# Attention maxima computed from two row halves of TensorE, with 24 loads a step in place of 12

### What does this kernel compute?

```python
q, k, v = (heads(x @ W + b) for W, b in ((Wq, bq), (Wk, bk), (Wv, bv)))   # (B, 16, 512, 16)
scores = einsum("bhqd,bhkd->bhqk", q, k) / sqrt(16)
scores = where(allowed, scores, -inf)         # layer 0: top 64 keys; layer 3: causal; layer 1: all
out = einsum("bhqk,bhkd->bhqd", softmax(scores, -1), v)
out = out.transpose(0, 2, 1, 3).reshape(B, T, C) @ Wo + bo
```

### Which lines change?

The maxima are taken from four of the six products instead of six (high-high, high-middle, middle-high, middle-middle), so from 64 rows. Even heads have these in rows 0 to 63, odd heads in rows 64 to 127; the other two products and the shift rows of the odd heads move to the lower half. `rows` now does the heads of a tile in one group, behind the first `columns` of the tile; an odd head writes to the other bank of its slot. A group of two slots waits for both before its first matmul. Since even and odd heads lie in different partitions, each of the 12 loads of a step becomes two of half the size. The shift is needed in rows 96 to 127 (even) and 0 to 31 (odd), so the transposed maxima have 128 rows, and the copies that spread them and the selectors are two each.

```diff
-            slots = [(0, 0), (0, 1), (1, 0), (0, 2), (2, 0), (1, 1)]
+            slots = [(0, 0), (0, 1), (1, 0), (1, 1), (0, 2), (2, 0)]
...
+        def row_place(x, t, j):
+            W = max_width(t)
+            per_slot = min(GH, 2 * heads_per_bank(W))
+            return row_bank(row["max", x.n, t, j // per_slot]) + j % 2, j % per_slot // 2 * W
+        def slot_rows(odd, slot):
+            return D * slot + (0 if not odd else 64 if slot < 4 else -32)
+        def shift_rows(odd):
+            return slice(0, 32) if odd else slice(96, P)
+        def heads_of(v, odd):
+            return v.rearrange("p (h u n) -> p h u n", u=2, n=T)[:, :, odd]
...
                     for dst, q, m in ((qs, 0, a_), (ks, 1, b_)):
-                        part = scratch[x.b, m, q, x.g * GH * D:(x.g + 1) * GH * D]
-                        sp.dma_start(copy_rows(dst[x.g][D * slot:D * slot + D, :], T),
-                                     part.rearrange("(h d) n -> d h n", d=D)).then_inc(ld[x.g], 16)
+                        part = scratch[x.b, m, q, x.g * GH * D:(x.g + 1) * GH * D].rearrange("(h u d) n -> u d h n", u=2, d=D)
+                        for odd in range(2):
+                            r = slot_rows(odd, slot)
+                            sp.dma_start(heads_of(dst[x.g][r:r + D, :], odd), part[odd]).then_inc(ld[x.g], 16)
...
-            def rows(x, t, j):
+            def rows(x, t):
                 W = max_width(t)
                 per_slot = min(GH, 2 * heads_per_bank(W))
-                u = row["max", x.n, t, j // per_slot]
-                first = row_slot(u) if j % per_slot == 0 else row_bank(u)
-                bank = first + j % per_slot // heads_per_bank(W)
-                o = j % heads_per_bank(W) * W
                 fold = sparse and t == 0
-                mm = nc.tensor.matmul(s.ps[:, bank, o:o + W], qs[x.g][0:R, j * T + t * P:j * T + (t + 1) * P],
-                                      ks[x.g][0:R, j * T:j * T + W], start=True, stop=not causal and not fold)
...
+                for part in range(GH // per_slot):
+                    row_slot(row["max", x.n, t, part])
+                shared = per_slot == GH and (causal or fold)
+                for heads in ((0, 1), (2, 3)) if shared else ((0, 1, 2, 3),):
+                    last = {}
+                    for j in heads:
+                        bank, o = row_place(x, t, j)
+                        r = slice(64, P) if j % 2 else slice(0, 64)
+                        last[j] = nc.tensor.matmul(s.ps[:, bank, o:o + W], qs[x.g][r, j * T + t * P:j * T + (t + 1) * P],
+                                                   ks[x.g][r, j * T:j * T + W], start=True, stop=not causal and not fold)
+                    for j in heads:
...
+                        if (j + 1) % per_slot == 0:
+                            last[j].then_inc(s["sc"], 1)
...
             def maxima_to_rows(x):
...
-                    mm = nc.tensor.matmul(s.ps[96:P, bank, t * P:(t + 1) * P], mt[x.par][:, t * 32:(t + 1) * 32],
+                    mm = nc.tensor.matmul(s.ps[:, bank, t * P:(t + 1) * P], mt[x.par][:, t * P:(t + 1) * P],
                                           c.identb[:, :], start=True, stop=True)
...
                         columns(x_, kt, j)
-                        rows_ahead(n, kt, j)
+                        if j == 0:
+                            rows_ahead(n, kt)
...
-                nc.scalar.copy(mrow[x.par][96:P, :], s.ps[96:P, bank, :]).then_inc(s["ex"], 1)
+                nc.scalar.copy(mrow[x.par], s.ps[:, bank, :]).then_inc(s["ex"], 1)
...
-                nc.gpsimd.tensor_copy(copy_rows(qs[x.g][96:P, :], T),
-                                      mrow[x.par][96:P, None, :].to_broadcast([32, GH, T])).then_inc(s["rp"], 1)
+                for odd in range(2):
+                    r = shift_rows(odd)
+                    one = nc.gpsimd.tensor_copy(heads_of(qs[x.g][r, :], odd),
+                                                mrow[x.par][r, None, :].to_broadcast([32, GH // 2, T]))
+                    if odd == 0:
+                        ch.link(one)
+                one.then_inc(s["rp"], 1)
```

More of the change, by code:

```diff
@@ L408, in attention @@
             ("qs", NG * GH * T, BF16), ("ks_", NG * GH * T, BF16), ("pt", 2 * GH * T, F32), ("selb", GH, BF16),
-            ("nmf", 2 * NT, F32), ("mtb", 2 * TPB * 32, BF16), ("mrow", 2 * T, BF16),
+            ("nmf", 2 * NT, F32), ("mtb", 2 * TPB * P, BF16), ("mrow", 2 * T, BF16),
             ("vsb", 2 * TPB * GH * 32, F32), ("osb", T, F32), ("rden", TPB * GH, F32)]
@@ L425, in attention @@
         nm = [s["nmf"][:, i * NT:(i + 1) * NT] for i in range(2)]
-        mt = [s["mtb"][:, i * TPB * 32:(i + 1) * TPB * 32] for i in range(2)]
+        mt = [s["mtb"][:, i * TPB * P:(i + 1) * TPB * P] for i in range(2)]
         mrow = [s["mrow"][:, i * T:(i + 1) * T] for i in range(2)]
@@ L633, in last_output @@
                         mm.then_inc(s["sc"], 1)
-            def rows(x, t, j):
+            def rows(x, t):
                 W = max_width(t)
                 per_slot = min(GH, 2 * heads_per_bank(W))
-                u = row["max", x.n, t, j // per_slot]
-                first = row_slot(u) if j % per_slot == 0 else row_bank(u)
-                bank = first + j % per_slot // heads_per_bank(W)
-                o = j % heads_per_bank(W) * W
                 fold = sparse and t == 0
-                mm = nc.tensor.matmul(s.ps[:, bank, o:o + W], qs[x.g][0:R, j * T + t * P:j * T + (t + 1) * P],
-                                      ks[x.g][0:R, j * T:j * T + W], start=True, stop=not causal and not fold)
[L646 to L652, removed]
+                for part in range(GH // per_slot):
[9 more added lines that the diff above has]
+                    for j in heads:
+                        bank, o = row_place(x, t, j)
+                        if causal:
+                            last[j] = nc.tensor.matmul(s.ps[:, bank, o + t * P:o + W], c.identb[:, :], c.causal[:, :],
+                                                       start=False, stop=True)
+                        if fold:
+                            last[j] = nc.tensor.matmul(s.ps[:, bank, o:o + P], c.fold[:, :], c.lnm[:, 0:P], start=False,
+                                                       stop=True)
+                        if (j + 1) % per_slot == 0:
+                            last[j].then_inc(s["sc"], 1)
@@ L728, in between_tiles, with rows_ahead @@
                     key_row(b + 2)
-            def rows_ahead(n, kt, j):
+            def rows_ahead(n, kt):
                 x, t = step((TPB * n + kt + LEAD) // TPB), (kt + LEAD) % TPB
                 if x is not None:
-                    if t == 0 and j == 0:
-                        pe.wait_ge(ld[x.g], 192 * x.b + 192)
-                    rows(x, t, j)
+                    if t == 0:
+                        pe.wait_ge(ld[x.g], 384 * x.b + 384)
+                    rows(x, t)
             x_transposes(0, 0)
@@ L758, in _ @@
             for rho in range(LEAD):
-                for j in range(GH):
-                    rows_ahead(0, rho - LEAD, j)
+                rows_ahead(0, rho - LEAD)
                 if rho == TPB:
@@ L946, in maxima @@
                 W = max_width(t)
-                per_bank_ = heads_per_bank(W)
-                n_ = min(GH, 2 * per_bank_)
+                n_ = min(GH, 2 * heads_per_bank(W))
                 bank = wait_slot(row["max", x.n, t, part])
@@ L953, in maxima @@
                         m = maskb[x.bp][:, t * T:t * T + W]
-                        o = jj % per_bank_ * W
-                        scores = s.ps[:, bank + jj // per_bank_, o:o + W]
+                        place, o = row_place(x, t, n_ * part + jj)
+                        scores = s.ps[:, place, o:o + W]
                         one = nc.vector.tensor_tensor_reduce(scores, scores, m, 1.0, -3e38, ALU.add, ALU.max,
@@ L959, in maxima @@
                     return
[L960 to L966, removed]
+                to = nm[x.par][:, first:first + n_]
+                scores = s.ps[:, bank:bank + 2, 0:n_ // 2 * W]
+                if n_ > 2:
+                    to = to.rearrange("p (b a) -> p b a", a=2)
+                    scores = scores.rearrange("p a (b w) -> p b a w", w=W)
+                nc.vector.tensor_reduce(to, scores, AX.X, ALU.max).then_inc(s["mx"], 1)
             def split(x):
-                parts = mt[x.par].rearrange("p (t c) -> p t c", t=TPB)
-                whole = nm[x.par].rearrange("p (t j) -> p t j", t=TPB)
+                parts = mt[x.par].rearrange("p (t u c) -> p t u c", t=TPB, c=32)[:, :, 0:4:3]
+                whole = nm[x.par].rearrange("p (t j) -> p t j", t=TPB)[:, :, None, :].to_broadcast([P, TPB, 2, GH])
                 dve.wait_ge(s["mx"], row["max", x.n, TPB - 1, 1] + 1)
@@ L975, in split @@
                     dve.wait_ge(s["st"], col["shift", x.n - 2] + 1)
-                ch.link(nc.vector.tensor_copy(parts[:, :, 0:GH], whole))
```

(20 more changed lines are left out.)

### What does the profiler show before the change?

How to read it: one execution, slowest core, us unless ns; L and a number is a source line. 1 busy time by engine, 2 the same in 40 slices (tenths; PEclk the granted TensorE clock), 3 DMA queues, 4 the chain that set the end, 5 groups by cost and what they waited for, 6 DMA issues and landing times. The chain is left out here.

```text
span 2136.9 us, 24507 instructions
## 1 busy us (share of the span) xinstructions
PE 1824.9 (85%) x8480; PEld 1009.9 (47%) x8548; DVE 1450.6 (68%) x2814; ACT 858.8 (40%) x1496; POOL 269.0 (13%) x349
## 2 busy tenths in 40 slices
PE   7779989795388999969999988878868998899797
PEld 6534545442362333334455565556634554444365
DVE  5377787546958777659875466778766665499725
ACT  1245445358616666631121124411145556522332
POOL 3001112100001111111000000000003445200200
PEclk9889999898698999979999999999989999999899
DMA  6143121000014222300000010000024232000000
GB/s 220 37 95 77 38 74 46 1 0 0 10 52 103 73 68 59 102 16 0 1 1 1 0 45 1 20 1 0 1 83 97 59 89 80 1 0 0 0 10 30
DMA packets 88861, 85.02 MB, mean 40 GB/s; under 512 B 13717, under 2 KB 83875, under 8 KB 88484
## 3 DMA queue, kind: packets, MB, share of 16 engines
q1 hardware_dynamic: 88740, 83.46, 14.2%
HBM read 62.44 MB, written 20.97 MB: 39 GB/s over the span
## 5 line engine op out<-in xcount | busy, mean ns | idle before, releaser
L1233 ACT ACTIVATE a_pt<-a_ps 128x512 f32<-128x512 f32 (+1 forms) x608 | 327.2, 579 | 270.5 <-PE a_ps L661 132.7
L966 DVE TENSOR_REDUCE a_nmf<-a_ps 128x2 f32<-128x1024 f32 (+2 forms) x224 | 253.7, 1145 | 83.0 <-PE a_ps L644 41.5
L644 PE MATMUL a_ps<-a_ks_,a_qs 96*128 96x512 bf16 (+3 forms) x768 | 255.3, 345 | 44.6 <-DVE a_nmf L966 12.1
L661 PE MATMUL a_ps<-a_qs,a_ks_ 128*128 128x512 bf16 (+3 forms) x711 | 229.0, 328 | 3.5 <-POOL a_qs L1283 1.9
L2116 PE MATMUL m_r_ps<-m_wq,m_r_xfb 128*128 128x512 f32 x384 | 174.8, 602 | 1.8 <-DVE m_r_prod L2456 1.8
L682 PE MATMUL a_ps<-a_pt,a_vsb 128*32 128x512 f32 (+3 forms) x1536 | 163.6, 498 | 7.4 <-POOL a_pt L1290 4.3
L661 PEld LDWEIGHTS a_ps<-a_qs,a_ks_ 128*128 128x128 bf16 x768 | 75.2, 98 | 178.8 <-ACT a_pt L1233 83.8
L1283 POOL COPY a_qs<-a_mrow 32x2048 bf16<-32x2048 bf16 x48 | 91.6, 1909 | 533.9 <-ACT a_mrow L1171 533.7
L956 DVE CUSTOM_DVE_ANT_0 a_ps<-a_ps,a_maskb 128x128 f32<-128x128 f32 (+3 forms) x256 | 118.8, 520 | 38.4 <-PE a_ps L644 29.5
L644 PEld LDWEIGHTS a_ps<-a_ks_,a_qs 96*128 96x128 bf16 x768 | 74.9, 99 | 120.2 <-DVE a_nmf L966 43.1
L3208 PE MATMUL i_s_ps<-i_s_xfb,i_wx 128*128 128x512 f32 x256 | 115.1, 592 | 0.0
(11 more groups left out here) (490 smaller groups left out, 3462.5 us busy)
## 6 DMA issues: line engine op xcount, KB each, us to landing
a_qs<-a_scratch SPq DMA_DIRECT2D x288, 64.0 KB, 2.9
a_ks_<-a_scratch SPq DMA_DIRECT2D x288, 64.0 KB, 3.0
a_scratch<-a_hib SPq DMA_DIRECT2D x48, 128.0 KB, 1.8
a_scratch<-a_midb SPq DMA_DIRECT2D x48, 128.0 KB, 1.8
a_scratch<-a_lob SPq DMA_DIRECT2D x48, 128.0 KB, 1.7
tok_x1b<-in_xT SPq DMA_DIRECT2D x2, 2048.0 KB, 10.1
m_wq<-in_m_wqkv SPq DMA_DIRECT2D x1, 3072.0 KB
tok_x0b<-in_xT SPq DMA_DIRECT2D x4, 512.0 KB, 7.1
```

The source lines that it names most:

```text
L644: mm = nc.tensor.matmul(s.ps[:, bank, o:o + W], qs[x.g][0:R, j * T + t * P:j * T + (t + 1) * P], ks[x.g][0:R, j * T:j * T + W], start=True ...
L661: mm = nc.tensor.matmul(s.ps[:, bank, o:o + W], ks[x.g][:, j * T + kt * P:j * T + (kt + 1) * P], qs[x.g][:, j * T + q0:(j + 1) * T], start ...
L966: nc.vector.tensor_reduce(nm[x.par][:, first:first + n_], scores, AX.X, ALU.max).then_inc(s["mx"], 1)
L1233: nc.scalar.activation(to, copy_rows(s.ps[:, bank, 0:heads * (T - q0)], T - q0), ACT.Exp).then_inc(s["ex"], 1)
```

### How fast was the old version?

| | before |
|---|---|
| median of 3 runs | 2134.83 us (2134.49 to 2134.97) |
| the profiled execution | 2138.99 us, span 2136.9 us |
| granted TensorE clock, mean | 0.935 |
| PE busy | 1824.9 us (85%) |
| DVE busy | 1450.6 us (68%) |
| ACT busy | 858.8 us (40%) |
| POOL busy | 269.0 us (13%) |
| layer 0 attention, 300 to 350 us: PE / DVE / ACT busy | 45.5 / 37.3 / 23.3 of 50 us |
| layer 1 attention, 800 to 850 us: PE / DVE / ACT busy | 47.1 / 36.4 / 32.0 of 50 us |
| layer 3 attention, 1700 to 1750 us: PE / DVE / ACT busy | 47.8 / 33.8 / 28.1 of 50 us |

### Faster or slower?

New time over old: 1.0218, so slower.

The changed kernel took 2182.85 us (2180.91 to 2184.68, 4 runs) against 2134.9 us before: a ratio of 1.0218, 95% interval 1.0203 to 1.0234. It is 48 us slower, where 2121 us was forecast. The profiled execution took 2181.36 us, with a span of 2179.6 us (before 2136.9) at a mean granted TensorE clock of 0.934 (before 0.935).

A forecast was written before the change was run, and what follows sets the result against it. TensorE was taken to bind in the attention stages, busy 45 to 48 of 50 us. From 2134.8 us, 45 of gain and 31 of cost gave about 2121 us, in a range of 2098 to 2148.

The forecast's parts named there:

- TensorE binds in the attention stages, and the two row halves run at the same time: Attention stages: TensorE is busy 45 to 48 of 50 us; four `rows` of 512 columns take 0.43 us instead of 0.87.
- A plain tile goes at about 3.0 us, set by the loop through VectorE: Attention: VectorE's two reductions, the first pair and hand-overs loop in about 3.0 us, so a plain tile gains 0.25 us.
- Tiles with other work gain the full 0.43 us or more, 23 us in all for layer 1: Layer 1: only tiles with other work gain 0.43 us or more, plain tiles 0.25; 23 us of a possible 28.
- Layers 0 and 3 gain 0.7 us a step, 22 us: Layers 0 and 3: 0.7 of 0.95 us a step, since short last tiles end on GpSimd's spreading; 22 of 30 us.
- The loads cost about 23 us at the starts (10 for layer 1, 10 for layer 3, 3 for layer 0), and later steps keep up: Layer starts: first step's loads take 11.3 us instead of 5.6; later steps have 13 us or more for 11.3 of issues.
- Serial maxima before the first step, and GpSimd's second copy, add about 8 us: Before the first step and in GpSimd's copying: serial maxima and the second copy together add about 8 us.
- The sum: Whole kernel: 2134.8 - 45 + 31, about 2121 us; faster by over 0.2% had a chance of 0.62.
- The strongest way to a slower kernel: Halves overlap little, or VectorE's loop takes nearly every tile's gain, while starts pay for loads: 2150 us; slower, chance 0.26.

### Why was the prediction wrong?

The main cause of the loss is that a tile's four maxima products wait for both PSUM slots and are issued as one group. With each pair of heads waiting for its own slot again, and the two pairs issued apart, the changed kernel went from 2182.85 to 2149.06 us; the group alone, put into the kernel before, made that 50 us slower (2187.71 against 2137.66 us). The second cause is the doubled number of loads, 25 us in the changed kernel and 31 us alone in the kernel before (2168.24 us), part as waits for loads and part as a lower granted clock at the starts of layers 1 and 3. With both undone the kernel took 2124.07 us, 13 us less than before.

In what follows, a plain tile is one in which TensorE has no other work than scores and values, and a step is the four tiles of four heads. A layer's first interval runs from GpSimd's first spreading of maxima to its second. Point by point:

- **TensorE binds in the attention stages, and the two row halves run at the same time.** Right in the mechanism, but with a term left out. Four products of 512 columns took 0.54 us from the first to the next instruction, where four took 0.87 and 0.43 was counted. The 0.11 us more is the change from half-row to full-row products; the change back costs as much (below), so a group saves TensorE some 0.22 us a tile and not 0.43. The prediction put the change of form at nothing. By this estimate TensorE's own work in the 64 tiles of layer 1 shrinks by 14 us and not by 28.
- **A plain tile goes at about 3.0 us, set by the loop through VectorE.** Right: 2.93 us, from 3.24.
- **Tiles with other work gain the full 0.43 us or more, 23 us in all for layer 1.** This is the step that failed. The prediction saw the loop of VectorE's two reductions, but not that the other work (products for q, k and v, the transposes of the results, the output) passes through the same two PSUM slots. A group that needs both slots therefore waits until VectorE has read that product too, and VectorE has no maxima to read meanwhile. A tile with a q and k product waited 1.5 to 1.8 us for VectorE where waits in such places were 0.5 to 0.6 us before. In layer 1 the maxima's products waited 46.4 us for VectorE, and some 9 us when each pair waited for its own slot. Behind its first interval, layer 1 gained 0.7 us instead of 23: plain steps were faster (12.9 us, from 13.9) and the steps with q and k products slower (21.7, from 19.9). That layer 1 as a whole took 249.8 us instead of 245.0 is for the most part the doing of the loads: the first interval was 5.5 us longer, and 4.3 of that were gone with 12 loads and the group kept.
- **Layers 0 and 3 gain 0.7 us a step, 22 us.** Wrong, and the group is not all of it. In the changed kernel layer 0 lost 5.6 us and layer 3, behind its first interval, 8.7. With both costs undone the steps took 247.2 and 207.2 us, against 250.2 and 205.0 before: a gain of 3.0 in the one and a loss of 2.2 in the other, where 11 each was counted. Two things stand in the trace. A change between full-row and half-row products costs about 0.1 us each time, as much as a pair of 256 columns saves (half of 0.22). And a plain step starts when GpSimd has spread the maxima, which now takes 2.13 us instead of 1.89; TensorE's wait for it was 1.02 us in a plain step, and 0.78 to 0.96 before, so this is the smaller part. That the two together make the whole difference was only argued.
- **The loads cost about 23 us at the starts (10 for layer 1, 10 for layer 3, 3 for layer 0), and later steps keep up.** Right in the sum: 25 us came back with 12 loads. The largest waits in the changed kernel were 5.35 us for the first loads of layer 1 and 5.61 for those of layer 3, then 2.3 to 6.0 us for loads of the second or third step, and none behind those, though most plain steps of layer 3 were shorter than the 13 us counted. That the sum came out so near is in part luck. Layer 0 had no wait for loads at all, and the other two cost more than 10 each: with 24 loads and the pairs apart, what lies ahead of layer 1's and layer 3's first spreading and in their first intervals was 24 us longer than with 12. The clock was no term of the prediction: in the 100 us around the first spreadings it was granted at 0.81 and 0.78, against 0.86 before.
- **Serial maxima before the first step, and GpSimd's second copy, add about 8 us.** Not taken apart. With both main costs undone, 7.9 us more than before lie ahead of the three first spreadings.
- **The sum.** 45 us of gain against 31 of cost was forecast. What the runs show is about 13 us of gain net of the small copies, 25 for the loads, and 34 for the group, which was in the sum only as a smaller gain in plain tiles. The strongest way to a slower kernel was named (the loop through VectorE takes the gain, the starts still pay), but its 2150 us lies 33 us below the measured time: the group did not only take the gain, it added waits that were not there.

### What carries over to other kernels?

Two buffers let two engines overlap only if the consumer can hold one while the producer fills the other; a producer that takes both at once, to have a larger group, gives that up, and pays most where other work uses the same buffers in turn. Before grouping, list everything that passes through the slots, and let each part of the group wait for its own slot: here the wait alone was worth 23 us. Issues at a fixed cost a piece (0.47 us here) made smaller transfers free in the later steps and expensive at the start of a stage, where what counts is the number of issues ahead of the first use. And a wait at such a start can cost more than its length, when the engine that waited then runs at a lower granted clock: compare the clock by stretches, since the mean over the whole span (0.934 and 0.935) hid it.

### What did the hardware show that was not expected?

A change between full-row and half-row products is not free. TensorE with its weight loads (PEld) in layer 1, in the changed kernel with its products issued pair by pair, each pair waiting for its own slot:

```profile
859.94 0.10 PEld L664 LDWEIGHTS a_ps<-a_ks_,a_qs 64*128 64x128 bf16 x2 [0.23 <-issue]
859.95 0.39 PE L664 MATMUL a_ps<-a_ks_,a_qs 64*128 64x512 bf16 x2
...
860.26 0.11 PEld L684 LDWEIGHTS a_ps<-a_qs,a_ks_ 128*128 128x128 bf16 x2 [0.23 <-ACT a_pt L1258]
860.27 0.61 PE L684 MATMUL a_ps<-a_qs,a_ks_ 128*128 128x512 bf16 x2
...
860.80 0.10 PEld L664 LDWEIGHTS a_ps<-a_ks_,a_qs 64*128 64x128 bf16 x2 [0.42 <-issue]
860.81 0.39 PE L664 MATMUL a_ps<-a_ks_,a_qs 64*128 64x512 bf16 x2
```

A pair takes 0.32 us (859.95 to 860.27) and two full-row products 0.54 us (860.27 to 860.81), where 512 columns are 0.22 us: each change of form adds some 0.1 us, the length of a weight load, and the load starts only with its own product. It is the same for other widths: in this trace a product of the other form most often starts 0.32, 0.26, 0.21 and 0.15 us behind one of 512, 384, 256 and 128 columns, and one of the same form 0.22, 0.17, 0.11 and 0.06 us. In the kernel before, a 96-row product started 0.22 us behind a 128-row one. So what the two pairs of a tile save by lying side by side, 0.43 us, is eaten by four changes at 0.11; the group of four has only two changes. The gain of the separate pairs in layer 1 (a plain tile at 2.72 us instead of 3.24) then must come for a good part from shorter waits, perhaps because VectorE gets both heads of a slot sooner; that was not tried by itself. The Trainium skill says of this, in "TensorE: Matmul & The Clock Gate", Part 3: "LDWEIGHTS overlaps with in-flight MATMULs only when row_grp differs", where row_grp is the set of row groups that an instruction uses. Where "differs" means that no group is shared, the trace agrees for the change of form: a full-row product shares rows with a half-row one, and the load did not overlap; for one full-row product after another it does not, since these followed at 0.22 us with a load of 0.10 us each in between, and the measurement decides.

GpSimd's memsets held VectorE up: a VectorE `TENSOR_SCALAR` on 128x2 elements took 2.36 us beside them and 0.16 us without, and four of 256 elements 5.90 us and 1.38 us, while its batch-norm statistics between the two took 4.00 us beside them and 4.01 without. The Trainium skill ("SBUF — State Buffer", "SBUF: two separate sides") describes a pair of ports that GpSimd and a VectorE instruction in a two-port mode share as an exclusive lock, where the loser blocks for the whole instruction. The trace agrees: the instruction of 2.36 us began at 636.73, so it ended at 639.09, and the first of two memsets that took 7.24 us from 635.56 ended at about 639.2.

A DMA issue on SyncE took 0.47 us for 32 KB as for 64 KB, while the time to landing fell from 2.9 to 1.8 us.

The granted clock followed the loads. With twice the loads TensorE waited for them at the starts of layers 1 and 3, and its first four products behind a wait of 5.39 us filled 1.89 us, at the lower of the two levels, where behind a wait of 1.49 us they filled 1.04.
